# Three-kind attention as a straight program: projections and shifts placed inside the global part, maxima taken for four heads at once

**Trace summary.** The page is one execution under the profiler, slowest core; times in us unless marked ns, Lnnn a source line. Parts: engine busy times, 40 slices in busy tenths (PEclk is TensorE's granted clock), DMA queues, the critical chain, the costliest instruction groups (busy, mean ns, idle before and its releaser), DMA issues.

```text
span 8183.3 us, 224930 instructions
## 1 busy us (share of the span) xinstructions
PE 6823.9 (83%) x99744; PEld 4218.3 (52%) x99744; DVE 5119.6 (63%) x6512; ACT 3254.2 (40%) x4736; POOL 2495.9 (31%) x1738
## 2 busy tenths in 40 slices
PE   7879999999987679999999986767676888888886
PEld 2236666666652246666666655555443444444444
DVE  7878898999964468888888862232222444444431
ACT  7855556666641045555665540000011222222231
POOL 0036566666531246566665530000000000000000
PEclk8889999999997789999999995555676777777786
DMA  0011111111110011111111110000001000000001
GB/s 15 1 36 45 41 46 41 48 49 42 48 45 0 0 44 42 44 45 46 44 45 46 40 30 0 0 0 0 0 15 42 1 1 1 1 1 1 1 11 46
DMA packets 85141, 205.20 MB, mean 25 GB/s; under 512 B 17424, under 2 KB 42256, under 8 KB 81936
## 3 DMA queue, kind: packets, MB, share of 16 engines
q1 hardware_dynamic: 84240, 191.50, 7.9%
HBM read 64.56 MB, written 1.05 MB: 8 GB/s over the span
## 4 chain that ended last, share of the span: by engine, by line
PE 71%; DVE 13%; issue 7%; ACT 6%; POOL 1%; DMA 1%; DVEq 0%; POOLq 0%; SPq 0%; ACTq 0%
PE ps L692 12%; PE ps L740 8%; PE ps L789 4%; PE ps L1441 4%; PE ps L709 4%; PE ps L755 3%; PE ps L1725 3%; PE ps L1755 3%; PE ps L799 2%; PE ps L778 2%; PE ps L1774 2%; PE ps L723 2%; PE ps L2114 1%; PE ps L2144 1%; DVE g_rec L1536 1%
## 5 line engine op out<-in xcount | busy, mean ns | idle before, releaser
L648 POOL TENSOR_TENSOR b_sp<-b_raw,b_tab 128x512 f32<-128x512 f32 x768 | 1176.8, 1554 | 148.7 <-ACT b_raw L830 142.7
L692 PE MATMUL ps<-b_wqkv,b_xs 128*128 128x512 f32 x2304 | 1141.0, 618 | 20.7 <-DMA b_xs<-b_y 10.2
L740 PE MATMUL ps<-b_vp,b_pt 32*32 32x64 f32 x24576 | 731.2, 216 | 33.0 <-issue 23.6
L740 PE MATMUL ps<-b_v,b_pt 32*32 32x64 f32 x24576 | 724.5, 214 | 39.5 <-issue 39.5
L654 POOL TENSOR_TENSOR b_a<-b_a,b_inv 128x1024 f32<-128x1024 f32 x192 | 490.5, 2555 | 798.9 <-DVE b_a L1009 798.9
L740 PEld LDWEIGHTS ps<-b_vp,b_pt 32*32 32x32 f32 x24576 | 554.3, 105 | 332.4 <-issue 328.3
L1070 POOL COPY g_ws<-g_w 128x384 f32 x16 | 8.1, 509 | 2283.1 <-DVE resid L1555 2281.6
L1817 ACT ACTIVATE g_pr<-ps 128x512 f32<-128x512 f32 x704 | 366.4, 601 | 837.6 <-PE ps L1755 772.2
L942 DVE TENSOR_TENSOR b_a<-b_raw,b_tab 128x1024 f32<-128x1024 f32 x384 | 610.7, 1590 | 87.9 <-ACT b_raw L830 85.8
L692 PEld LDWEIGHTS ps<-b_wqkv,b_xs 128*128 128x128 f32 x2304 | 410.9, 192 | 438.4 <-issue 396.1
L830 ACT COPY b_raw<-ps 128x1024 f32<-128x1024 f32 x384 | 389.0, 1013 | 576.6 <-PE ps L692 575.1
(11 more groups left out here) (316 smaller groups left out, 13171.3 us busy)
## 6 DMA issues: line engine op xcount, KB each, us to landing
b_vp<-b_v SPq DMA_DIRECT2D x192, 384.0 KB, 3.5
b_vp<-b_v SPq DMA_DIRECT2D x192, 128.0 KB, 3.4
m_w<-in_wexp SPq DMA_DIRECT2D x32, 578.0 KB, 4.5
b_wqkv<-in_watt SPq DMA_DIRECT2D x12, 1536.0 KB, 7.7
b_xs<-b_y SPq DMA_DIRECT2D x384, 32.0 KB, 2.8
f_x<-b_y SPq DMA_DIRECT2D x96, 128.0 KB
b_wf<-in_wffn SPq DMA_DIRECT2D x12, 537.5 KB, 4.7
b_wo<-in_watt SPq DMA_DIRECT2D x12, 512.0 KB, 4.9
```

Source lines behind the costliest of these rows:

```text
L648: m = nc.gpsimd.tensor_tensor(out[:, :, c, :], raw[:, :, 1 - c, :], sin, ALU.mult)
L692: m = nc.tensor.matmul(bank(k, at[name] + n), xs[:, :], k.b.wqkv[:, INNER * part + 512 * n:INNER * part + 512 * n + 512], start=True, stop ...
L740: m = nc.tensor.matmul(k.ps[rows, BANK * t.pv + 64 * head:BANK * t.pv + 64 * head + 64], pt[rows, head % 2, head // 2 % 4, c, :], v[rows, ...
```

**Timings so far.**

| what | value |
|---|---|
| median of three runs | 8191.63 us (8183.7 to 8195.05) |
| profiled execution, its own time | 8185.19 us |
| its span | 8183.3 us |
| PE, DVE, ACT busy | 83%, 63%, 40% of the span |
| chain that ended last | PE 71%, DVE 13%, issue 7%, ACT 6% |
| first and last exponential of stage G | 6447.8 and 7860.6 us |
| reciprocal of 1024 columns (stages E and G) | x32, 6558 ns each |
| maximum over 1024 columns (line 1832) | x256, 1219 ns each |
| granted clock, 7600 to 7700 and 7700 to 7800 us | 0.89 and 0.59 of full speed |

**Computes.**

```python
def _L1_attn_b_ref(x, w_qkv, w_out):          # stage G, x: (2, 1024, 128)
    H, DH, WIN, DIL = 16, 8, 128, 4
    scale = 1.0 / np.sqrt(DH).astype(np.float32)
    q, k, v = jnp.split(x @ w_qkv, 3, axis=-1)
    ...
    s_loc = jnp.einsum('bnihd,bnjhd->bnhij', qw, kw) * scale     # windows of 128 tokens
    o_loc = jnp.einsum('bnhij,bnjhd->bnihd', jax.nn.softmax(s_loc, axis=-1), vw)
    ...
    s_dil = jnp.einsum('bighd,bjghd->bghij', qd, kd) * scale     # every fourth token
    o_dil = jnp.einsum('bghij,bjghd->bighd', jax.nn.softmax(s_dil, axis=-1), vd)
    s_glb = jnp.einsum('bihd,bjhd->bhij', q, k) * scale          # all tokens with all
    o_glb = jnp.einsum('bhij,bjhd->bihd', jax.nn.softmax(s_glb, axis=-1), v)
    o = (o_loc + o_dil + o_glb) * (1.0 / 3.0)
    return o.reshape(b, s, d) @ w_out
...
def _L1_attn_a_ref(x, W_attn, W_proj):        # stage E
    ...
    L = jax.nn.softmax(jnp.einsum('bhtd,bhld->bhtl', q, k_l), axis=-1)
    y = L @ (P @ (N @ v))
    return y.transpose(0, 2, 1, 3).reshape(B, T, C) @ W_proj
```

**Modification.** The loops over batch rows and head groups in stage G are written out, as one straight sequence of eight turns. GpSimd no longer stages anything: the projections read the layer-norm output and the weights directly, and k, v and the regrouped v have two buffers each. Only the first turn projects ahead of its maxima. In all others the four projections, and in every turn the shift products of the second and third kind, are put behind the value products of blocks 2, 4, 6, 8, 10 and 12 of the global part, in banks 6 and 7; VectorE collects them instead of ScalarE. The maxima are taken for four heads at a time: one step fills four banks (all heads, 512 keys) and one reduction covers 2048 columns, with a second one over 512 columns in half of the steps. The last step of the maxima lies beside the first block of the global part. The end of a turn (spreading the sums of the dilated kind, its multiplication, the projection and the addition) is placed between the first three maxima steps of the next turn; there the reciprocal is replaced by a logarithm and an exponential with scale -1 on ScalarE, by halves. The projection is split into two accumulating products. Stage E takes the same logarithm and exponential for its normalization. GpSimd clears two more tiles at the start of E and of G.

```diff
--- before.py
+++ after.py
@@ -1053,11 +1051,11 @@
...
-    for t in [k.g.v, k.g.vd] + k.g.mcs + k.g.mats + [k.g.mc2, k.g.za]:
+    for t in [k.g.v, k.g.vd, k.g.v2, k.g.vd2] + k.g.mcs + k.g.mats + [k.g.mc2, k.g.za]:
         i = nc.gpsimd.memset(t[:, :], 0.0)
...
@@ -1529,21 +1527,40 @@
-def results_vector(dve, k, n, first, add=None, regroup=False):
+def inverse_scalar(act, k, n, first, p):
+
+    nc, s = k.nc, k.s
+    for c in range(NCH):
+        act.wait_ge(s.g_bc, n * NCH + c + 1)
+        nc.scalar.activation(k.g.rec[:, CH * c:CH * c + CH], bank(k, first + c), ACT.Ln).then_inc(s.g_norm, 1)
+    for c in range(NCH):
+        act.wait_ge(s.g_norm, p + (c + 1))
+        half = k.g.rec[:, CH * c:CH * c + CH]
+        nc.scalar.activation(half, half, ACT.Exp, scale=-1.0).then_inc(s.g_norm, 1)
+
+
+def last_vector(dve, k, p):
+
+    nc, s = k.nc, k.s
+    for c in range(NCH):
+        half = slice(CH * c, CH * c + CH)
+        dve.wait_ge(s.g_norm, p + (NCH + c + 1))
+        i = nc.vector.tensor_tensor(k.g.acc[:, half], k.g.y[:, half], k.g.rec[:, half], ALU.mult)
+    i.then_inc(s.g_acc, 1)
+
+
+def results_vector(dve, k, n, first, norm, add=None):
 
     nc, s = k.nc, k.s
     dve.wait_ge(s.g_bc, n * NCH + NCH)
     nc.vector.reciprocal(k.g.rec[:, :], bank(k, first, 2)).then_inc(s.g_norm, 1)
-    dve.wait_ge(s.g_norm, n + 1)
+    dve.wait_ge(s.g_norm, norm)
     out = k.g.acc if add is None else k.g.t
     i = nc.vector.tensor_tensor(out[:, :], k.g.y[:, :], k.g.rec[:, :], ALU.mult)
     if add is not None:
         i.then_inc(s.g_own, 1)
         dve.wait_ge(s.g_own, add)
-        acc, t = k.g.acc[:, :], k.g.t[:, :]
-        if regroup:
-            acc, t = acc.rearrange("p (m r) -> p r m", r=DIL), t.rearrange("p (r m) -> p r m", r=DIL)
-        i = nc.vector.tensor_tensor(acc, acc, t, ALU.add)
+        i = nc.vector.tensor_tensor(k.g.acc[:, :], k.g.acc[:, :], k.g.t[:, :], ALU.add)
     i.then_inc(s.g_acc, 1)
 
 
...
@@ -1574,6 +1591,7 @@
                 act.wait_ge(s.e_lst, it * 4 + n + 1)
                 nc.scalar.activation(k.g.f[n][:, :], bank(k, n), ACT.Exp).then_inc(s.e_lexp, 1)
             results_scalar(act, k, a.first_norm + it, 4, a.first_pv + (it + 1) * 4)
+            inverse_scalar(act, k, a.first_norm + it, 4, a.first_inv + it * 2 * NCH)
@@ -1668,19 +1686,21 @@
             i.then_inc(s.grp_maxed, 1)
             dve.wait_ge(s.grp_neg, a.first_max + it + 1)
             nc.vector.tensor_tensor(k.g.qas[0][:, :], k.g.q[:, :], bank(k, 6, 2), ALU.add).then_inc(s.grp_aug, 1)
-            results_vector(dve, k, a.first_norm + it, 4)
+            last_vector(dve, k, a.first_inv + it * 2 * NCH)
             project_vector(dve, k, a.first_proj + it, b, 1.0)
...
+ITEMS = {2: "shift1", 4: "shift2", 6: "q", 8: "k", 10: "v", 12: "vd"}
...
 
 def mixed_tensor(pe, k, a):
     nc, s = k.nc, k.s
     follow(pe, k, a.after)
...
-            for n in range(TILES):
-                i = nc.tensor.matmul(k.ps[:, BANK * 6 + 128 * n:BANK * 6 + 128 * n + 128],
-                                     strided(k.g.xb, everyone, n // 2, 128 * (n % 2), 128), k.g.ws[:, 256:384], start=True, stop=True)
-            i.then_inc(s.g_vd, 1)
-            pe.wait_ge(s.grp_ready, gi * 3 + 3)
...
-            hold(pe, k, s.g_vds, it + 1)
-            for n in range(0, MAXIMA, 2):
-                if n >= 4:
-                    hold(pe, k, s.g_max, it * MAXIMA + n - 2)
-                for c in range(2):
...
-            hold(pe, k, s.g_max, (it + 1) * MAXIMA)
-            hold(pe, k, s.grp_ready, gi * 3 + 3)
-            for kind in range(3):
-                hold(pe, k, s.grp_aug, a.first_max + it * 3 + kind)
+    pe.wait_ge(s.loaded, a.loaded)
+    pe.wait_ge(s.pads, a.pads)
+    for t, old, new in zip(turns, [None] + turns, turns[1:] + [None]):
+        if old is None:
+            project_tensor(k, t, "q")
+            pe.wait_ge(s.grp_ready, t.gi * 3 + 1)
+            project_tensor(k, t, "k")
+            pe.wait_ge(s.grp_ready, t.gi * 3 + 2)
+            project_tensor(k, t, "v")
+        pe.wait_ge(s.grp_ready, t.gi * 3 + 2)
+        for n in range(MAXIMA - 1):
+            if n in (1, 2):
+                pe.wait_ge(s.g_max, t.it * REDUCED + reduced(n - 1))
+            elif n == 3 and old is None:
+                pe.wait_ge(s.g_vds, t.it + 1)
+            elif n == 3:
+                pe.wait_ge(s.grp_done, t.gi)
+            elif n >= 4:
+                pe.wait_ge(s.g_max, t.it * REDUCED + reduced(n - 2))
+            maxima_tensor(k, t.kk, n, maxima_set(n))
+            if n == 0 and old is None:
+                pe.wait_ge(s.grp_ready, t.gi * 3 + 3)
+                project_tensor(k, t, "vd")
+            if n == 0 and old is not None:
+                last_tensor(pe, k, old)
+            if n == 1 and old is not None:
+                finish_tensor(pe, k, old)
+        pe.wait_ge(s.g_max, t.it * REDUCED + reduced(MAXIMA - 3))
+        shift_rows(pe, k, 0, k.g.mcs[0])
+        pe.wait_ge(s.g_max, t.it * REDUCED + reduced(MAXIMA - 2))
+        pe.wait_ge(s.grp_aug, t.max + 1)
+        for block in range(BLOCKS + 1):
+            for u in range(GH * block, min(GH * block + GH, MIX)):
+                if u >= GH:
+                    pe.wait_ge(s.g_exp, t.exp + u - 3)
+                score(k, t, u)
+            if block == 0:
+                maxima_tensor(k, t.kk, MAXIMA - 1, GH)
+            if block == 1:
+                pe.wait_ge(s.g_max, t.it * REDUCED + REDUCED)
+            for kind in range(2):
+                if block == ENDS[kind] + 1:
+                    results_tensor(pe, k, t.norm + kind, RESULT_BANK[kind])
+            if block == ENDS[0] + 1:
+                pe.wait_ge(s.grp_aug, t.max + 3)
+                if new is not None:
+                    pe.wait_ge(s.g_vds, new.it + 1)
+            if block == ENDS[1] + 1:
+                pe.wait_ge(s.g_acc, t.norm + 1)
+            for u in range(max(GH * block - GH, 0), GH * block):
+                pe.wait_ge(s.g_exp, t.exp + u + 1)
+                value(k, t, u)
+            what = ITEMS.get(block)
+            if what in ("shift1", "shift2"):
+                kind = 1 if what == "shift1" else 2
+                pe.wait_ge(s.grp_aug, t.max + kind)
                 shift_rows(pe, k, 0, k.g.mcs[kind])
-            for kind, units in enumerate(KINDS):
-                first = it * MIX + sum(len(u) for u in KINDS[:kind])
-                pe.wait_ge(s.grp_aug, a.first_max + it * 3 + 3)
-                if kind == 2:
-                    pe.wait_ge(s.g_acc, a.first_norm + it * 3 + 1)
...
-                        i.then_inc(s.g_st, 1)
...
-                        i.then_inc(s.g_pv, 1)
-                results_tensor(pe, k, a.first_norm + it * 3 + kind, RESULT_BANK[kind], a.first_proj + it if kind == 2 else None)
+            elif what is not None and new is not None:
+                if what == "q":
+                    pe.wait_ge(s.grp_aug, t.max + 3)
+                else:
+                    pe.wait_ge(s.grp_ready, new.gi * 3 + {"k": 1, "v": 2, "vd": 3}[what])
+                project_tensor(k, new, what)
+    last_tensor(pe, k, turns[-1])
+    finish_tensor(pe, k, turns[-1])
+def last_tensor(pe, k, t):
+
+    nc, s = k.nc, k.s
+    results_tensor(pe, k, t.norm + 2, RESULT_BANK[2])
+    pe.wait_ge(s.g_acc, t.norm + 2)
+    for c in range(NCH):
+        nc.tensor.matmul(bank(k, 6 + c), t.wp, k.g.acc[:, CH * c:CH * c + CH], start=True, stop=False)
+
+
+def finish_tensor(pe, k, t):
+
+    nc, s = k.nc, k.s
+    pe.wait_ge(s.g_acc, t.norm + 3)
+    for c in range(NCH):
+        nc.tensor.matmul(bank(k, 6 + c), t.wp, k.g.t[:, CH * c:CH * c + CH], start=False, stop=True).then_inc(s.g_proj, 1)
+TOPS = TILES * NCH
+MAXIMA = TOPS + DIL
+REDUCED = MAXIMA + 1
+
+
+def reduced(n):
+    return n + 1 if n <= TOPS else n + 2
+
+
+def maxima_tensor(k, kk, n, to):
+
+    nc = k.nc
+    if n < TOPS:
+        t, c = n // NCH, n % NCH
+        for j in range(GH):
+            i = nc.tensor.matmul(bank(k, to + j), k.g.q[headrows(j), 128 * t:128 * t + 128],
+                                 kk[headrows(j), CH * c:CH * c + CH], start=True, stop=True)
+    else:
+        for half in range(2):
+            for j in range(GH):
+                i = nc.tensor.matmul(k.ps[:, BANK * (to + j) + 256 * half:BANK * (to + j) + 256 * half + 256],
+                                     strided(k.g.q, headrows(j), n - TOPS, 128 * half, 128),
+                                     strided(kk, headrows(j), n - TOPS, 0, 256), start=True, stop=True)
+    i.then_inc(k.s.g_smax, 1)
+def maxima_vector(k, n, at):
+
+    nc = k.nc
+    heads = bank(k, at, GH).rearrange("p (j n) -> p j n", j=GH)
+    if n < TOPS:
+        t, c = n // NCH, n % NCH
+        out = k.g.kn[:, GH * t:GH * t + GH] if c else tops(k.g.mcs[0][:, :], GH * t, GH)
+        i = nc.vector.tensor_reduce(out, heads, AX.X, ALU.max)
+        if t // 4 == c:
+            own = LOCAL * (t % 4)
```

(146 more changed lines are left out.)

135 lines of the change are left out of this document (46 added, 89 removed).

**Outcome.** The kernel now needs 5.8% less time.

The changed kernel takes 7720.43 us (median of four runs, 7716.0 to 7722.8) against 8191.73 us (8183.7 to 8195.05). The ratio is 0.9425, 95% interval 0.9409 to 0.9442: 471 us less. Its profiled execution took 7722.8 us, with a span of 7721.0 us.

The account below looks back on a forecast made before the run. Stage G was taken as a chain paced by one engine at a time: net about 49 us a turn, 392 in eight, less about 15, plus about 35 in stage E, less a few for clears; 7780 us, range 7715 to 7860.

Parts of the forecast that it names:

- the edges: Stage G: first projections and last end stay exposed, taking about 15 us off the eight turns' 392.
- Between the turns: Stage G, last value product to next maximum: 32.7 us shrink to about 1.5, old end costs some 6; saved about 25.
- The maxima: Stage G maxima: with four heads VectorE becomes the limit, 67 us become 50; saved 17 a turn.
- Before the global part: Stage G, last maximum to first global score: two of three shifts leave, 15 us become about 3; saved 12.
- Given back in the global part: Stage G global part: six added batches cost about 1.4 us each; with the moved maximum 10 us a turn.
- The running on from global to local to dilated blocks: Stage G: interleaving local and dilated blocks behind the results saves some 5 us a turn.
- Stage E: Stage E loses eight reciprocals of 6.56 us and gains short halves: about 35 us saved.
- The feared side: Written-out program starves TensorE of instructions, each turn grows to about 197 us, whole 8235 us; slower given 0.03.

**Why the prediction was right in sum, and where its terms were off.**

The forecast was 7780 us with a range of 7715 to 7860; measured were 7720.4 us, in the range and near its lower end. The saving is 471 us where some 411 were forecast. Of the 60 us between them, stage E makes 21 and stage G some 29 (52.5 us a turn where 49 were forecast, and 14 for the edges where 15 were); 9 lie between the medians' difference and that of the profiled executions.

**The main cause.** The change leaves the arithmetic as it was, takes waits out and lets TensorE run more products side by side or at the full clock: a turn of the three-kind attention (stage G) fell from 191.2 to 138.7 us, eight turns give 420 us less 14 at the edges, and the ends of the eight turns of the landmark attention (stage E) give 56. No one part carries it. Undone one at a time, the parts cost: reciprocals in place of logarithm and exponential 108 us (7828.2), the second and third shift with the last maxima step ahead of the global part 99 us (7819.6), two heads per maxima step in place of four 93 us (7813.6), the old turn's end ahead of the next maxima 64 us (7784.7). Moving the next turn's projections into the global part is worth nothing: with them ahead of the maxima the kernel took 7709.5 us.

**Between the turns: right, 25 us forecast, 27.2 measured.** The forecast lets the next turn's maxima start behind the last value product and lays the old turn's end between their first steps, at some 6 us. From the last value product to the next maximum 32.8 us became 1.3, and 4.3 us of the old turn's end stay between the first reductions. Two steps of the reason need mending. The reciprocal counts for more than its own length beside the exponentials: with it back, the first and third reductions are 7.7 us further apart. And part of the overlap's worth is that the first three maxima steps, which share one set of banks, wait for each other anyway: 3.5 us of such waits show up when the end is put ahead of them, and the maxima without it take 51.1 us where they take 51.7 with it.

**The maxima: right, 17 us forecast, 19.2 measured.** Four heads a step in place of two were to make VectorE the limit, at 50 us; the maxima take 47.5. The reason held as well: 16 steps bound by TensorE at 1.2 GHz (34.6 us busy of 36, granted clock 0.50) became bound by VectorE (35.95 of 36). With two heads a step, and reductions as wide as in the changed kernel, a step took 3.25 us on TensorE, against 2.2 and 2.8 us on VectorE with four heads, whose products take 1.14 us at a granted clock of 1.00 and 2.09 at 0.50. The Trainium skill, page "TensorEngine Tiling (Array Packing)", section "Key Properties", says that tiles of the array work independently and can run products in parallel. By that rule, the trace agrees: four products of different heads, two records of 0.59 to 0.69 us each, take 1.14 us together at the full clock.

**Before the global part: right, 12 us forecast, 12.3 measured** from the last maximum to the first score, with two of three shifts moved away (14.9 us to 2.6 in the mean, 1.8 in the turn shown). With the shifts back ahead, 14.3 us returned, and two of the three shifts took 3.8 us each and not 2.05, as did the second block's scores, 3.54 us and not 1.6: this serial chain of short products also ran at the slow clock (granted 0.50).

**Given back in the global part: wrong in its terms, and near in its sum by luck.** Six batches of products (two shifts and four projections) went into the global part. Each was priced at 1.4 us, on the ground that ScalarE idles 1.28 us in two blocks. That idle time is ScalarE's; the limit there is TensorE, which before the change was busy for all of 30 us in the middle of that part. Two blocks take 5.32 us without a batch (7105.20 to 7110.52) and 7.31 with a shift (7066.86 to 7074.17) or the v projection: 2.0 us, the whole batch. The regrouped v costs 3.9 (9.25 for two blocks, 7095.95 to 7105.20), since its 4.00 us of products read every fourth column as weights. The six together are 13.7 us and not 8.4. The running on from global to local to dilated blocks was priced at 5 us. From the last global value product to the last dilated one it gave 7.3 (30.3 to 23.0 us), but 2.8 us of local scores now stand ahead of that last global product (7112.59), so 4.5 are left. What made up for the batches is another thing that the forecast did not have: the part starts at the full clock (granted 1.00, where from 7213.3 to 7220.0 us of the old kernel it was 0.50). From its first score to the scores of the fifth block it takes 12.5 us, with a shift and the moved maxima step inside, and took 13.0 without them. Net 6.2 us are given back (76.8 to 83.0), where 5 were forecast.

**The projections, expected to be a gain, were none.** The forecast counted them in the 25 us between the turns, with the price of their batches against them. Put ahead of the maxima again, they expose 8.1 us (18.7 us from the last value product to the third reduction, against 10.7) and shorten the part from global to dilated by 9.8 (83.0 to 73.2 us), the length of the four batches. Seven passages make a loss of about 15 us by the period (138.7 against 136.5), at the edge of what the whole kernel's times can tell (ratios 0.9425 and 0.9414, intervals overlapping). What the change does gain on the old projections would come, by the traces, from dropping the GpSimd staging and the wait for all four collections before the first maxima step: the old path from the last addition to the first maximum was 15.5 us. No run put the staging back.

**Stage E: mis-sized, 35 us forecast, 56 measured** (7.2 us in the turn shown). Up to the start of the projection 5.4 us a turn went, the reciprocal's 6.56 us less what the logarithm and the exponential leave on the path. From there to the last addition another 1.8 went: the projection ran in 1.98 us in place of 3.78, at a granted clock of 1.00 in place of 0.50, after TensorE had waited 2.5 us and not 7.9. The forecast took no term for the clock. With the reciprocal back, the wait was 7.91 us and the projection took 3.51. The Trainium skill, page "TensorE: Matmul & The Clock Gate", section "What's actually happening", gives the two levels as 2.4 GHz for a busy array and 1.2 GHz for an idle one. By that rule, the trace agrees in stage E (granted 0.50 after the wait of 7.9 us, 1.00 after that of 2.5). In the old maxima it does not look so simple: TensorE was busy 96% of the stretch and was granted 0.50, and here the measurement decides.

What remains after the runs is 118 us: 471 less 353, the sum of the five differences with the projections as minus 11. The closer sequence of local and dilated blocks (4.5 us a turn, 36 in eight) and the dropped staging (about 7.4 us a passage, from 15.5 against 8.1, 52 in seven) would make about 90 of it. That is worked out from traces, no run took them apart, and effects of undoing one part at a time need not add up. The cause of the rest stays open.

The feared side, a written-out program that starves TensorE of instructions, did not show: without the loops, two blocks of the global part take 5.32 us in place of 5.40, and the batches between them start without a gap on TensorE. The forecast's sum for that side (eight turns of 197 us, 8235 us in all) leaves out the 35 us that stage E was to save; with them it is about 8200.

**What to carry to other kernels.**

Before moving work "into the gaps" of a loop, ask whose gaps they are: a batch put on the engine that sets the pace costs its full length there, however idle its partners look. Serial chains of short steps between two busy parts (a normalization, a shift, a reciprocal) are where overlap pays, and here it paid twice where TensorE then kept the full clock for what follows: in stage E 5.4 us for the wait and 1.8 for the projection behind it. When a step is bound by TensorE with part of its rows in use, try more independent row groups in it first: with the reader's reductions equally wide, four heads in place of two were worth 93 us here.

**What the runs showed of the hardware.**

- TensorE at 96% busy with two row groups of products was granted 0.50 of its clock for whole stretches (34.59 us of 36, and 31.52 of 32.5 with two heads a step), while the global part, whose scores use four row groups, ran at 1.00 in the middle (30.00 us busy of 30 before the change). The maxima with four row groups, busy for 26.41 us of 36, were granted 0.69.
- A batch of eight float32 products whose weights are every fourth column took 4.00 us at the full clock, and the same batch on neighbouring columns 2.05. Its weight loads took 329 ns each against 192.
- The reciprocal of 1024 columns takes 6.56 us on VectorE, and logarithm and exponential of as many on ScalarE 2.4 us (four halves of 0.6). The addition of 1024 columns takes 1.22 us.
